# Values product of an attention group: chunks spread over the heads behind it as none, one, two, one

## The edit

Where a head's place in its group was the chunk it computed, a table now says which chunks a head computes: none in the first head behind a group, chunk 0 in the second, 1 and 2 in the third, 3 in the fourth.

```diff
+            CHUNKS = {1: (0,), 2: (1, 2), 3: (3,)}
...
                         transpose_probs(i, h)
-                        if h >= 4:
-                            values(t.b, t.s, i, h // 4 - 1, (h % 4,))
-                        elif t.back1:
+                        if h % 4 in CHUNKS and h >= 4:
+                            values(t.b, t.s, i, h // 4 - 1, CHUNKS[h % 4])
+                        elif h % 4 in CHUNKS and t.back1:
                             last_b, last_s = (t.b, t.s - 1) if t.s else (t.b - 1, SC - 1)
-                            values(last_b, last_s, i - 1, G - 1, (h,))
+                            values(last_b, last_s, i - 1, G - 1, CHUNKS[h])
```

## What the kernel has to compute

```python
    qh = q.reshape(b, s, N_GROUPS, HEADS_PER_GROUP, HEAD_DIM).transpose(0, 2, 3, 1, 4)
    kh = k.reshape(b, s, N_GROUPS, HEAD_DIM).transpose(0, 2, 1, 3)
    vh = v.reshape(b, s, N_GROUPS, HEAD_DIM).transpose(0, 2, 1, 3)
    scores = jnp.einsum('bghsd,bgtd->bghst', qh, kh) * scale
    probs = jax.nn.softmax(scores, axis=-1)
    out = jnp.einsum('bghst,bgtd->bghsd', probs, vh)
    ...
x = x + _L0_xattn_ref(_layernorm(x, axis=-1), ctx_512, ctx_512, L0_xattn_Wc, L0_xattn_bc)
x = x + _L0_ffn_ref(_layernorm(x, axis=-1), L0_ffn_gate_kernel, L0_ffn_gate_proj, L0_ffn_up_proj, L0_ffn_down_proj)
```

## The kernel as it stood

| | |
|---|---|
| time, median of 3 (lowest to highest) | 9770.18 us (9763.78 to 9770.65) |
| profiled execution | 9766.52 us |
| its span | 9764.4 us |
| TensorE, VectorE, ScalarE, GpSimd busy | 94%, 66%, 45%, 54% |
| 1000 to 1600 us (attention): TensorE, VectorE, ScalarE busy | 519.17, 463.70, 397.84 us of 600 |
| granted TensorE clock in that stretch | 0.97 |

### Its profile

The page is one execution under the profiler, slowest core; times in us unless marked ns, Lnnn a source line. Parts: engine busy times, 40 slices in busy tenths (PEclk is TensorE's granted clock), DMA queues, the critical chain, the costliest instruction groups (busy, mean ns, idle before and its releaser), DMA issues.

```text
span 9764.4 us, 171795 instructions
## 1 busy us (share of the span) xinstructions
PE 9171.4 (94%) x44592; PEld 7700.9 (79%) x44593; DVE 6407.9 (66%) x10304; ACT 4437.6 (45%) x7458; POOL 5273.7 (54%) x5081
## 2 busy tenths in 40 slices
PE   7888888888895999999999999999999999999999
PEld 5777666667674788888888888888888888888888
DVE  6777777777775566666655666656666566656565
ACT  6666666666663333333333333333333333333333
POOL 3444444444444565666655665656665555655564
PEclk9999999999997999999999999999999999999999
DMA  2111111111112455555544555546555455555454
GB/s 88 48 50 49 53 50 48 48 50 54 47 47 63 107 112 119 126 117 113 116 106 106 129 114 111 112 107 135 113 116 110 105 110 114 132 109 112 111 124 81
DMA packets 664525, 918.17 MB, mean 94 GB/s; under 512 B 338193, under 2 KB 477457, under 8 KB 663954
## 3 DMA queue, kind: packets, MB, share of 16 engines
q0 software_dynamic: 209920, 604.72, 28.8%
q1 hardware_dynamic: 454162, 308.44, 12.1%
HBM read 1064.79 MB, written 376.45 MB: 148 GB/s over the span
## 4 chain that ended last, share of the span: by engine, by line
PE 60%; DMA 4%; issue 1%; DVE 1%; ACT 1%; SPq 1%; POOL 0%; DVEq 0%; ACTq 0%; POOLq 0%
PE bank L1520 39%; PE bank L1543 21%; DMA gu_raw<-in_L_ffn_up_proj 4%; SPq L1255 1%; ACT gu_hi L1354 1%; DVE gu_lo L1434 0%; ACT xT_hi L1347 0%; DVE h_lo L1451 0%; DVE h L1446 0%; POOL xg L1307 0%; DVE xT_lo L1428 0%; DVE h_hi L1449 0%; DVE xT L1423 0%; PE bank L1570 0%; DVEq L41 0%
## 5 line engine op out<-in xcount | busy, mean ns | idle before, releaser
L1307 POOL DMA_INDIRECT xg<-xn_rows,gather_row x2304 | 2753.5, 1195 | 2081.4 <-PE bank L1520 1452.4
L1520 PE MATMUL bank<-xT_hi,gu_hi 128*128 128x512 f32 (+2 forms) x6912 | 2553.7, 369 | 100.9 <-DVE xT_lo L1428 87.2
L1520 PE MATMUL bank<-xT_lo,gu_hi 128*128 128x512 f32 (+2 forms) x6912 | 2543.9, 368 | 0.0
L1520 PE MATMUL bank<-xT_hi,gu_lo 128*128 128x512 f32 (+2 forms) x6912 | 2543.7, 368 | 0.0
L1365 ACT ACTIVATE gated<-bank 128x512 f32<-128x512 f32 x432 | 258.4, 598 | 3042.0 <-PE bank L1520 3042.0
L1520 PEld LDWEIGHTS bank<-xT_hi,gu_hi 128*128 128x128 f32 x6912 | 1299.6, 188 | 278.0 <-issue 89.9
L1319 POOL DMA_INDIRECT out_rows<-rows_out,entry_now x576 | 1139.6, 1978 | 681.5 <-DVE rows_out L1458 322.6
L1520 PEld LDWEIGHTS bank<-xT_lo,gu_hi 128*128 128x128 f32 x6912 | 1299.8, 188 | 159.0
L1520 PEld LDWEIGHTS bank<-xT_hi,gu_lo 128*128 128x128 f32 x6912 | 1299.4, 188 | 158.6
L1446 DVE TENSOR_TENSOR h<-bank,gated 128x512 f32<-128x512 f32 x432 | 297.7, 689 | 1588.9 <-ACT gated L1365 1588.9
L1543 PE MATMUL bank<-d_hi,h_hi 128*128 128x512 f32 x3162 | 1256.0, 397 | 73.4 <-DVE h_lo L1451 73.3
(11 more groups left out here) (162 smaller groups left out, 14635.2 us busy)
## 6 DMA issues: line engine op xcount, KB each, us to landing
gu_raw<-in_L_ffn_gate_proj SPq DMA_DIRECT2D x576, 384.0 KB
gu_raw<-in_L_ffn_up_proj SPq DMA_DIRECT2D x576, 384.0 KB
d_raw<-in_L_ffn_down_proj SPq DMA_DIRECT2D x144, 1536.0 KB
xg<-xn_rows,gather_row POOLq DMA_INDIRECT x2304
x_t<-in_x SPq DMA_DIRECT2D x64, 512.0 KB, 4.8
inv_wide<-inverse_sums SPq DMA_DIRECT2D x512, 64.0 KB
out_rows<-x SPq DMA_DIRECT2D x64, 512.0 KB, 5.4
xn_rows<-xn SPq DMA_DIRECT2D x64, 512.0 KB, 6.4
```

The source lines that it names most:

```text
L1307: pool.indirect_dma_start(out=xg[:, m, :], out_offset=None, in_=quarter_rows, in_offset=bass.IndirectOffsetOnAxis(ap=gather_row[:, m:m + 1 ...
L1520: last = nc.tensor.matmul(bank[:, 0:cols], w[:, c, n, j * P:(j + 1) * P], v[:, c, 0:cols], start=(c == 0 and w is gu_hi and v is xT_hi), s ...
```

## Timing with the edit

New time over old: 1.0065, so slower.

The changed kernel took 9830.85 us (median; 9820.16 to 9834.69) against 9769.0 us for the kernel before, run beside it (9763.78 to 9770.65; four executions each): ratio 1.0065, 95% interval 1.0053 to 1.0078. It is 62 us slower.

What follows compares the result with a forecast made beforehand. No engine was taken to bound the whole attention tile: TensorE in heads 14 to 7, VectorE and ScalarE in 8 to 13. 9770 + 38 (tile) + 38 (clock) = 9846 us, 8 times in 10 between 9750 and 9915 us.

Steps and rivals of the forecast that it cites:

- The path in heads 12 to 15: Heads 12 to 15: TensorE's idle of 1.50 us grows to about 2.3 us; some 0.3 us a tile reach the router.
- Head 4: Head 4: projection waits for slot bases, starts 0.1 to 0.2 us earlier; pair behind it costs 0.46 us, 0.3 us net.
- heads 0 and 8: Heads 0 and 8: nothing waits for the moved work there, so no cost was put on it.
- Together 0.6 us a tile: Attention stage: the losses through the router and in head 4 sum to 0.6 us a tile, 38 us over 64.
- The clock: Behind the 2.3 us idle: TensorE's lower level may cost 1.6 us in 48 tiles, 77 us, weighed at one half, 38 us.
- The way to the other side: Attention stage: scores 0.85 us earlier pull maxima and exponentials forward, gaining half of 100 us, 9720 us; faster by over 0.2%: 0.22.

## Afterwards

### Why the prediction was right, and which of its terms were off

The main cause of the 62 us: the wait that was taken away (for pT_lo, the split of the transposed probabilities, ahead of a group's first pair of value matmuls) hid nothing that could run sooner. The idle in head 13 ends when ScalarE has made the normalised rows that TensorE transposes next, and the idle in head 4 ends when VectorE has written the slot bases, for which the output projection waits. The pairs of matmuls that used to run before those two waits now run behind them, where TensorE has no idle left for them to fill. That costs 0.42 us in each of 64 tiles (44.50 to 44.92 us), 27 us. And the idle ahead of the transposes grew from 1.50 to 2.45 us. Behind it TensorE's clock fell to its lower level (a slow stretch) in 13 of the 47 tiles that have no turn of the loop in them (the loop goes round once in four tiles), at 1.6 to 1.75 us each, 22 us; before, it did so in none. The rest of the 62 us is about 1 us in the 16 tiles with the loop's turn, 4 us in the expert stage, which is within its spread, and some 8 us by which the median times differ more than the two profiled executions.

- *The path in heads 12 to 15 does not shorten, the idle grows to 2.3 us, and 0.3 us reach the router.* Right. The wait came out at 2.45 us, the router starts 0.31 us later (4.13 against 3.82 us behind the transposes). With only the third group moved the undisturbed tile (one without a slow stretch behind the wait) grew by 0.24 us.
- *Head 4 loses 0.3 us net, since the projection can start only 0.1 to 0.2 us earlier.* Right in its mechanism, a little high. With only the first group moved the projection started 0.21 us earlier, the pair behind it cost 0.40 us, and the tile grew by 0.20 us. That the wait belongs to the slot bases is shown by writing them ahead of pT_lo, with all groups moved: the idle fell from 0.95 to 0.36 us, and the kernel took 9810.75 us.
- *Nothing waits in heads 0 and 8, so these moves cost nothing.* Not run alone. With only the first group moved the kernel took 9782.79 us and with only the third 9818.29 us, 12.4 and 47.9 us over the kernel before beside them, together 60.3 of 62 us; the undisturbed tile grew by 0.20 and 0.24 us, together 0.44 us against 0.42 us with all four moved.
- *Together 0.6 us a tile, 38 us.* Mis-sized: 0.42 us, 27 us.
- *The clock, at one half of 48 tiles times 1.6 us, 38 us.* The mechanism was right and the price of one tile too (1.6 to 1.75 us); the share was too high, 13 of 47, 22 us. The forecast also took the 48 tiles for tiles at full clock. They were so behind this wait, but 31 of the 47 had a slow stretch already, each more than 34 us behind the transposes, in heads 9 to 13, where it cost nothing: a tile took 44.50 us with it and without. That the clock makes the second part of the loss, and not the pair that now runs behind the wait, is shown by filling the idle with two more score pairs, with only the third group moved: no slow stretch was left behind the wait, against 16, and the 47 tiles took 26.4 us less in spite of the added work. The whole kernel took 9831.21 us all the same, 13 us more than unfilled (9818.29 us): the 16 tiles with the loop's turn took 32.6 us more.
- *The way to the other side: the earlier scores pull the chain forward and half of the 100 us is gained.* It did not happen. The scores did start 1.0 us earlier, but from head 8 to the next transposes of xn it took 15.5 us before, with the first group, the third or all groups moved, and with the slot bases written first.

The forecast, 9846 us, was 15 us above the measured 9830.85 us. The direction and the two mechanisms were right by reasoning, but part of the nearness is luck: the two terms, tile and clock, were 27 us too high together (49 of 76 us), and 13 us came that no term stood for.

### What to carry to other kernels

A wait at the top of the list of waits is worth what its removal lets start sooner, up to the next wait that another engine ends. Follow the engine to that next wait first; if its end is fixed elsewhere, the idle only moves there, and work that used to fill the time before it now comes behind it. Joining idle pieces into a longer one has a price of its own on TensorE: here the clock stayed full behind whole waits of 1.5 us in all 31 tiles before (and in all 37 with only the first group moved), and fell behind whole waits of 2.0 us in 10 of 35 tiles and of 2.45 us in 13 of 34 (all groups moved) and 16 of 38 (the third group alone). These are counts of this kernel and no threshold: with the slot bases written first, one slow stretch stood behind a wait of 1.31 us. And the price depends on the place: a slow stretch where TensorE waits for other engines anyway cost nothing here.

### What the runs showed that was not expected

- The longer idle ahead of the transposes did not always bring the clock down. Of the 47 tiles, 34 (all groups moved) and 38 (third group moved) had the wait whole, 2.2 us or more; 13 and 16 of them had a slow stretch behind it. In the other tiles the wait was shorter, because a slow stretch just before it had eaten into it, and none had one behind it. What decides between tiles with the same wait was not isolated.
- A slow stretch costs by where it lies. The 134 us at the lower level in heads 9 to 13 of the 47 tiles before cost nothing that shows (44.50 us with a stretch and without), and the 44 us behind the transposes after cost 22 us, half of their length.
- A few instructions more in the loop body of TensorE cost more than they compute. With four matmuls and their weight loads added for each tile, the 16 periods with the turn of the loop grew by 32.6 us, and a second idle of 3.3 us without a releaser stood behind each turn; adding them in three of four tiles only moved that idle and did not remove it (those 16 periods took 844.0 us, against 813.1 us with nothing added).
- Starting the projection 0.6 us sooner, by writing the slot bases first, shortened a tile by 0.18 us only. The other 0.4 us went in head 6, where the projection now met the wait for oT_lo, which hangs on ScalarE: the same story as the change itself, a wait lifted up to the next one.
